# x turned by VectorE and a scratch array instead of TensorE, in a fused layer norm, scan and ternary feed-forward kernel

### Which function is being tuned?

```python
xn = _layernorm(x)                       # over the 256 values of a token, no scale, no shift
# branch 1: products with W_toP, W_U, W_F; a gated scan over the tokens of a sequence
pre = einsum('btd,dp->btp', xn, W_toP)
U   = einsum('btd,dpa->btpa', xn, W_U)
Fg  = sigmoid(einsum('btd,dp->btp', xn, W_F))
t   = (U * W_V).sum(-1) + pre
lam = sigmoid(einsum('btp,pr->btr', Fg, W_lam))
u_in = einsum('btp,pr->btr', t, B_mat)
s_t = lam_t * s_(t-1) + u_t              # per sequence, 64 states
h1  = einsum('btp,pd->btd', t + einsum('btr,rp->btp', s, C_mat), W_fromP)
# branch 2: two layers with ternary weights and a low-rank term
h   = bitlinear(xn, w_fc) + gate * (xn @ v.T @ fast_b.T @ u.T)
r   = maximum(h, 0.0)
out = x + h1 + bitlinear(r * r, w_proj)
```

### What was edited?

x and the output are laid out so that a partition holds four neighbouring tokens instead of tokens 128 apart. For every tile but the first, VectorE's transpose turns the normalized tokens in blocks of 32 by 32; four DMAs put the blocks into a scratch array in memory and a fifth brings them back as xT. ScalarE and VectorE then split xT from on-chip memory instead of from TensorE's result banks. TensorE keeps the turning of the first tile alone. Products that have tokens as their weights read every fourth token of t and q. The q_h cast of odd steps moves to ScalarE, fg_low from GpSimd to VectorE, and several operations move to other steps.

```diff
-    x_t = x.rearrange("b t d -> (b t) d").rearrange("(n c p) d -> n p c d", c=CH, p=P)
-    out_t = out.rearrange("b t d -> (b t) d").rearrange("(n c p) d -> n p c d", c=CH, p=P)
+    x_t = x.rearrange("b t d -> (b t) d").rearrange("(n p c) d -> n p c d", c=CH, p=P)
+    out_t = out.rearrange("b t d -> (b t) d").rearrange("(n p c) d -> n p c d", c=CH, p=P)
+
+    turned = nc.dram_tensor("turned", [2 * KD * 4, 32, 4, P], F32, kind="Internal").ap()
+    turned_out = turned.rearrange("(n k) r a f -> n a r k f", n=2)
+    turned_in = turned.rearrange("(n k b) r a f -> n (b r) k (a f)", n=2, k=KD)
+
+    def by_chunk(row):
+
+        return row.rearrange("p (m c) -> p c m", c=CH)
...
# sync engine
+            def place_x(i, k):
+                sp.wait_ge(xTl_done, at(i, KD, 0))
+                sp.wait_ge(blk_done, at(i, 1, 0))
+                for a in range(4):
+                    sp.dma_start(turned_out[k % 2, a], xblk[32 * a:32 * a + 32, :, :]).then_inc(blk_put, 16)
+                sp.wait_ge(blk_put, at(i, PUTS, 0))
+                sp.dma_start(xT[:, :, :], turned_in[k % 2]).then_inc(xT_moved, 16)
+
+            place_x(1, 1)
+
             def tile_steps(i, k):
+                store_and_load(i, k)
+                if not (isinstance(i, int) and i + 2 >= NT):
+                    place_x(i + 2, k + 2)
...
# GpSimd
-            def fg_low(i):
-
-                pool.wait_ge(fgh_done, at(i, 1, 1))
-                pool.wait_ge(decay_ready, at(i, 1, 0))
-                pool.tensor_tensor(fg_l[:, :], fg[:, :], fg_h[:, :], ALU.subtract).then_inc(fgl_done, 1)
...
# ScalarE
             def xT_high(i, k):
                 for half in range(KD):
-                    act.wait_ge(xT_ready, at(i, KD, half + 1))
+                    if is_tile(i, 0):
+                        act.wait_ge(xT_ready, half + 1)
+                        act.activation(by_chunk(xT_h[:, 0, half, :]), m_bank[half][:, :].rearrange("p (c m) -> p c m", c=CH),
+                                       ACT.Copy).then_inc(xTh_done, 1)
+                        continue
+                    act.wait_ge(xT_moved, at(i, 16, 0))
                     act.wait_ge(p_ready, at(i, H, -H))
-                    act.activation(xT_h[:, k % 2, half, :], m_bank[half][:, :], ACT.Copy).then_inc(xTh_done, 1)
+                    act.activation(xT_h[:, k % 2, half, :], xT[:, half, :], ACT.Copy).then_inc(xTh_done, 1)
...
             def relu(i, h):
                 act.wait_ge(p_ready, at(i, H, h + 1))
                 act.wait_ge(q_done, at(i, H, h - 1))
+                if h % 2:
+                    act.wait_ge(qh_odd_done, at(i, H // 2, h // 2))
...
                 act.activation(q_buf[:, h % QR, :], r_buf[:, h % 2, :], ACT.Square).then_inc(q_done, 1)
+                if h % 2:
+                    act.wait_ge(q_used, at(i, H, h + 1 - QR))
+                    act.activation(q_h[:, h % QR, :], r_buf[:, h % 2, :], ACT.Square).then_inc(qh_odd_done, 1)
...
-                    if h == 0:
+                    if h == (2 if is_tile(i, 0) else 0):
                         xT_high(i + 1, k + 1)
...
# VectorE
+            def turn_blocks(i):
+                dve.wait_ge(xn_done, at(i, CH, CH))
+                if not is_tile(i, 1):
+                    dve.wait_ge(blk_put, at(i, PUTS, -PUTS))
+                dve.transpose(xblk[:, :, :].rearrange("p g (s c) -> p g c s", c=CH),
+                              xn[:, :, :].rearrange("p c (g r) -> p g c r", r=32)).then_inc(blk_done, 1)
+
+            def fg_low(i):
+                dve.wait_ge(fgh_done, at(i, 1, 1))
+                dve.wait_ge(decay_ready, at(i, 1, 0))
+                dve.tensor_tensor(fg_l[:, :], fg[:, :], fg_h[:, :], ALU.subtract).then_inc(fgl_done, 1)
...
-                dve.tensor_copy(q_h[:, h % QR, :], q_buf[:, h % QR, :]).then_inc(qh_done, 1)
-                dve.wait_ge(qh_done, at(i, H, h + 1))
+                if h % 2:
+                    dve.wait_ge(qh_odd_done, at(i, H // 2, h // 2 + 1))
+                else:
+                    dve.tensor_copy(q_h[:, h % QR, :], q_buf[:, h % QR, :]).then_inc(qh_even_done, 1)
+                    dve.wait_ge(qh_even_done, at(i, H // 2, h // 2 + 1))
...
             def tile_steps(i, k):
...
                     if h == 0:
                         t_low(i)
-                    if h == 1 and not last:
+                    if h == (2 if is_tile(i, 0) else 0) and not last:
                         xT_low(i + 1, k + 1)
+                    if h == 1 and two_more:
+                        moments(i + 2, k + 2)
                     if h == 2 and not is_tile(i, 0):
                         y_scaled(i - 1)
                     if h == 2 and two_more:
-                        moments(i + 2, k + 2)
+                        guess(i + 2)
+                    if h == 3 and not last:
+                        fg_low(i + 1)
+                        z_low(i + 1, k + 1)
+                    if h == 4 and not is_tile(i, 0):
+                        add_residual(i - 1, k - 1)
                     if h == 4 and two_more:
-                        guess(i + 2)
-                    if h == 4 and not last:
-                        z_low(i + 1, k + 1)
+                        norm(i + 2, k + 2, range(CH))
                     if h == 5 and not last:
                         decay_sum(i + 1)
-                    if h == 5 and not is_tile(i, 0):
-                        add_residual(i - 1, k - 1)
+                    if h == 5 and two_more:
+                        turn_blocks(i + 2)
                     if h == 6 and not last:
                         scan(i + 1, k + 1)
-                    if h == 7 and two_more:
-                        norm(i + 2, k + 2, range(CH))
                     split_q(i, h)
...
# TensorE
             def uz_product(i, k):
                 pe.wait_ge(xTl_done, at(i, KD, KD))
+                pe.wait_ge(scan_done, at(i, 1, 0))
+                pe.wait_ge(zl_done, at(i, 1, 0))
...
-                    toks = slice(c * P, (c + 1) * P)
                     for n, (t, w) in enumerate(((t_h, wfrom_h), (t_h, wfrom_l), (t_l, wfrom_h))):
-                        pe.matmul(dst, t[:, toks], w[:, :], start=(c % 2 == 0 and n == 0), stop=False,
+                        pe.matmul(dst, by_chunk(t[:, :])[:, c], w[:, :], start=(c % 2 == 0 and n == 0), stop=False,
...
-                        ins = pe.matmul(dst, m[:, h % QR, c * P:(c + 1) * P], tern2[:, h, :], start=False,
+                        ins = pe.matmul(dst, by_chunk(m[:, h % QR, :])[:, c], tern2[:, h, :], start=False,
...
                     if not last:
-                        if h == 0:
-                            turn_x(i + 1)
                         if h == 2:
                             gate_product(i + 1, k + 1)
-                        if h == 3:
                             uz_product(i + 1, k + 1)
                         if h == 4:
                             decay_product(i + 1)
                         if h == 6:
                             t_product(i + 1, k + 1)
-                        if h == 7:
-                            c_product(i + 1)
...
                         project(i - 1, h - LAG + H)
+                    if h == 7 and not last:
+                        c_product(i + 1)
```

More of the change, by code:

```diff
@@ L41 @@
 LAG = 2
+PUTS = 4 * 16
 QR = 4
@@ L150, in build @@
         xn = sb("xn", [P, CH, D])
+        xblk = sb("xblk", [P, KD * 4, P])
+        xT = sb("xT", [P, KD, TOK])
         xT_h = sb("xT_h", [P, 2, KD, TOK], F32R)
@@ L213, in build @@
         xn_done = sem("xn_done")
+        blk_done = sem("blk_done")
+        blk_put = sem("blk_put")
+        xT_moved = sem("xT_moved")
         xT_ready = sem("xT_ready")
@@ L235, in build @@
         q_done = sem("q_done")
-        qh_done = sem("qh_done")
+        qh_even_done = sem("qh_even_done")
+        qh_odd_done = sem("qh_odd_done")
         ql_done = sem("ql_done")
@@ L295, in _, with store_and_load @@
                 sp.dma_start(xbuf[:, n, :, :], x_t[n]).then_inc(x_loaded[n], 16)
+            def place_x(i, k):
[6 more added lines that the diff above has]
+            place_x(1, 1)
             def tile_steps(i, k):
+                store_and_load(i, k)
+                if not (isinstance(i, int) and i + 2 >= NT):
+                    place_x(i + 2, k + 2)
+            def store_and_load(i, k):
                 if is_tile(i, 0):
@@ L383, in _ @@
                 pool.tensor_tensor(lo, of, hi, ALU.subtract).then_inc(split_lo, 1)
-            fg_low(0)
             moments_of(1)
             def tile_steps(i, k):
-                if not is_tile(i, NT - 1):
-                    fg_low(i + 1)
                 if not (isinstance(i, int) and i + 2 >= NT):
@@ L555, in norm @@
                 dve.wait_ge(rstd_done, at(i, 1, 1))
-                dve.wait_ge(xT_ready, at(i, KD, 0))
+                if is_tile(i, 1):
+                    dve.wait_ge(xT_ready, KD)
+                elif not is_tile(i, 0):
+                    dve.wait_ge(blk_done, at(i, 1, -1))
```

(17 more changed lines are left out.)

### What did one profiled run look like?

One profiled execution on the slowest core, in us unless ns is written; L12 is line 12 of the kernel. 1 busy time (PEld: TensorE's weight loads), 2 busy tenths in 40 slices (PEclk: granted clock), 3 DMA queues, 4 the chain that ended last, 5 costly groups with the idle time before them and its releaser, 6 DMA issues.

```text
span 832.2 us, 15341 instructions
## 1 busy us (share of the span) xinstructions
PE 802.6 (96%) x4752; PEld 693.0 (83%) x4752; DVE 661.9 (80%) x1232; ACT 490.6 (59%) x808; POOL 244.4 (29%) x753
## 2 busy tenths in 40 slices
PE   2699999999999999999999999999999999999997
PEld 2588888888888888888888888888888888888876
DVE  4868878877887877888887788787788888788774
ACT  3555666565665556566566566555656655655663
POOL 4431223332223333222333322333322233332200
PEclk9989999999999999999999999999999999999999
DMA  8000111101111110111110111111011111011001
GB/s 268 2 1 1 52 51 51 52 3 51 52 51 50 50 30 20 50 50 50 50 50 12 39 50 50 50 50 38 12 50 50 50 50 50 21 31 51 26 26 52
DMA packets 37949, 37.41 MB, mean 45 GB/s; under 512 B 2704, under 2 KB 37280, under 8 KB 37920
## 3 DMA queue, kind: packets, MB, share of 16 engines
q1 hardware_dynamic: 36000, 36.51, 14.1%
q10 hardware_dynamic: 1920, 0.54, 0.4%
HBM read 20.27 MB, written 16.78 MB: 45 GB/s over the span
## 4 chain that ended last, share of the span: by engine, by line
PE 94%; DVE 2%; issue 2%; POOL 1%; ACT 0%; DMA 0%; DVEq 0%
PE bank L826 29%; PE bank L818 28%; PE bank L755 16%; PE bank L819 7%; PE bank L807 6%; PE bank L768 4%; PE bank L797 1%; PE bank L788 1%; PE bank L787 1%; PE bank L798 1%; DVE sign L659 0%; DVE xn L558 0%; PE bank L876 0%; DVE s_row_inv L713 0%; DVE y_sb L609 0%
## 5 line engine op out<-in xcount | busy, mean ns | idle before, releaser
L446 ACT ACTIVATE r_buf<-bank,s 128x512 f32<-128x512 f32 x256 | 176.4, 689 | 293.0 <-PE bank L819 293.0
L826 PE MATMUL bank<-tern,q_h 128*128 128x256 f32 x1024 | 254.6, 283 | 0.8 <-DVE q_l L603 0.8
L826 PE MATMUL bank<-tern,q_l 128*128 128x256 f32 x1024 | 250.8, 279 | 0.0
L601 DVE CAST q_h<-q_buf 128x512 fp32r<-128x512 f32 x256 | 130.3, 509 | 138.2 <-ACT q_buf L452 136.9
L818 PE MATMUL bank<-xT_h,tern 128*128 128x512 f32 x512 | 202.4, 395 | 0.5 <-ACT low_st L495 0.5
L818 PE MATMUL bank<-xT_l,tern 128*128 128x512 f32 x512 | 202.8, 396 | 0.0
L826 PEld LDWEIGHTS bank<-tern,q_h 128*128 128x128 f32 x1024 | 192.6, 188 | 9.8 <-DVE q_l L603 1.0
L826 PEld LDWEIGHTS bank<-tern,q_l 128*128 128x128 f32 x1024 | 192.5, 188 | 8.5
L603 DVE TENSOR_TENSOR q_l<-q_buf,q_h 128x512 fp32r<-128x512 f32 x256 | 179.2, 700 | 8.8
L375 POOL TENSOR_TENSOR fg_l<-fg,fg_h 128x512 fp32r<-128x512 f32 x32 | 41.6, 1301 | 457.0 <-ACT fg_h L426 457.0
L452 ACT ACTIVATE q_buf<-r_buf 128x512 f32<-128x512 f32 x256 | 161.3, 630 | 10.9
(11 more groups left out here) (136 smaller groups left out, 1170.9 us busy)
## 6 DMA issues: line engine op xcount, KB each, us to landing
xbuf<-L_attn_x SPq DMA_DIRECT2D x32, 512.0 KB, 4.5
out<-obuf SPq DMA_DIRECT2D x31, 512.0 KB, 3.2
wfc_nat<-L_ffn_w_fc SPq DMA_DIRECT2D x1, 1024.0 KB, 11.8
wpj_nat<-L_ffn_w_proj SPq DMA_DIRECT2D x1, 1024.0 KB, 9.2
wu_nat<-L_attn_W_U SPq DMA_DIRECT2D x1, 512.0 KB, 8.6
out<-obuf SPq DMA_DIRECT2D x2, 256.0 KB, 2.2
wv_all<-L_attn_W_V ACTq DMA_DIRECT2D x1, 256.0 KB, 5.4
wtop_nat<-L_attn_W_toP ACTq DMA_DIRECT2D x1, 128.0 KB, 6.6
```

What stands on the lines that cost most here:

```text
L446: act.activation(r_buf[:, h % 2, :], p_bank[h % 2][:, :], ACT.Relu, scale=s1[:, h:h + 1]).then_inc(r_done, 1)
L601: dve.tensor_copy(q_h[:, h % QR, :], q_buf[:, h % QR, :]).then_inc(qh_done, 1)
L826: ins = pe.matmul(dst, m[:, h % QR, c * P:(c + 1) * P], tern2[:, h, :], start=False, stop=(h == H - 1 and m is q_l), skip_group_check=True)
```

### How long did it take before?

| | |
|---|---|
| time, median of 3 runs | 835.07 us (834.87 to 835.65) |
| the profiled execution's own time | 834.0 us |
| its span | 832.2 us |
| TensorE products, busy | 802.6 us (96%) |
| TensorE weight loads, busy | 693.0 us (83%) |
| VectorE, busy | 661.9 us (80%) |
| ScalarE, busy | 490.6 us (59%) |
| GpSimd, busy | 244.4 us (29%) |
| share of TensorE in the chain that ended last | 94% |
| mean granted TensorE clock | 0.993 |

### Faster or slower?

Run time went up by 26.9%.

The changed kernel takes 1059.62 us (median of 4 runs, 1057.58 to 1060.92) against 834.97 us before: a ratio of 1.2689, 95% interval 1.2666 to 1.2712, or 224.7 us more. The profiled execution took 1060.92 us, its span is 1059.1 us, and the mean granted TensorE clock is 0.991, as before (0.993): the clock is no part of the difference.

What follows compares the result with a forecast made beforehand. TensorE bounds the kernel before at 24.56 us a tile; products 6.5, passes 9.6, puts and get 7.7, split 1.9 make a 25.7 us round. That is 34 us more over 30 tiles: 869 us, 8 in 10 between 809 and 892.

Steps and rivals of the forecast that it cites:

- the list of what the change adds: Per tile: eight transposes leave TensorE's chain, and a longer way for x, 25.7 us against 24.56, takes their place.
- the 256-column products: TensorE's products in the way of x: 20 of them, each half of a 512-column product's 0.24 us.
- The saving: Eight transposes per tile leave TensorE's chain: at most 0.79 us a tile, 24 us over 31 tiles.
- The longer way for x: VectorE's transpose, four puts, one get, the split, then the next tile's gate product: 1.1 us more per tile.
- the round: x followed from one gate product to the next: 25.7 us against 24.56, so 34 us more over 30 tiles.
- 15 passes of 0.64 us: ScalarE's relu to z_high, then VectorE's z_low to the transpose: 9.6 us in all.
- the split and the gate and uz products: After the get: three split passes, 1.9 us, then gate and uz products, counted within 6.5 us of products.
- The puts and the get: x's trip through memory: puts at a store's 3.2 us, get at a load's 4.5 us, 7.7 together.
- The way to the other side: Puts and get under 6 us, round below TensorE's work, only the transposes' 24 us show: 811 us; faster 0.36.

### Why was the prediction wrong in size, though not in direction?

The prediction forecast slower, 869 us with 809 to 892 as its range, because x would take a way round that is longer than TensorE's work on a tile. The kernel is slower, at 1059.6 us, but by another cause. The one that was forecast lay hidden behind it; left alone it makes the kernel slower too (927.3 us with the other cause gone), so the direction is not mere luck.

**The main cause is the strided weight load.** project and from_product, which add a hidden block and t into the output, load tokens as weights, and the new layout makes them load every fourth float32 value. Such a load takes 326 ns instead of 188 and the loads start 0.233 us apart instead of 0.117, so a product of 256 columns no longer hides it. With this stride alone put into the kernel before, that kernel went from 834.5 to 1082.9 us, 248 us more; with the stride alone taken out of the changed kernel, the products stood 0.117 us apart again and the time fell from 1059.6 to 927.3 us.

**The step that failed: the list of what the change adds.** The prediction took the 256-column products at half of a 512-column one, 0.12 us, in both kernels, and did not price the new read pattern of the weights at all, though the diff shows it in two lines. A tile of TensorE's work, which it held at 24.56 us less the transposes, took 31.3. The two lines carry much of the chain: project alone was 29% of it before.

**The saving was about right.** Eight transposes of 0.79 us a tile were to give back 24 us. Compared with the kernel before with the stride alone, the changed kernel's steady tiles are 0.97 us shorter (31.27 us against 32.24). That the totals agree still better (248.3 us for the stride less 24.5 us is 223.8; 224.7 us was measured) is in part luck, since the changed kernel loses some 10 us in its start and first tiles, which the steady tiles happen to make up.

**The longer way for x was a true mechanism, but not the one that binds.** The prediction followed x once round, from one gate product over VectorE's transpose, the puts into memory, the get and the split to the next gate product, and had this round bind at 25.7 us a tile. In the changed kernel TensorE needs 31.3 us a tile and the round hides behind it: with the puts and gets left out for all tiles but one, the kernel still took 1060.8 us. With the stride alone gone the round does bind, at 27.4 us a tile and 927.3 us, which is above the forecast's range too. Two of its terms were short by 1.7 us together. VectorE's transpose takes 2.03 us; the prediction's 15 passes of 0.64 us do not say how much of them it is, but they come out if it counts as two, 1.28 us. And between the landing of x and from_product it had the split and the gate and uz products, 4.8 us; in the kernel without the stride this took 5.7 us (492.53 to 498.22), as VectorE's moments and its scaling of the output, which were left out, end 0.5 us after those products. The puts and the get were right only in sum: 7.7 us priced and 7.5 measured, with 3.95 us for the puts instead of 3.2, since four issues stand in a row, and 3.6 for the get instead of 4.5.

**The way to the other side was wrong too.** It said that if the trip were short, only the transposes' saving would show, at 811 us. With the stride gone and the trip gone, the kernel took 902.5 us. By its chain, VectorE's longer row of work ahead of its scan holds up the product with C_mat and then the next tile, at 26.0 us a tile; in 13 tiles a lower clock behind that wait adds 1.3 us more. No run with another order has tried this by itself. So there are three limits, one behind the other: 31.3 us of TensorE with strided weights, 27.4 us of the round, 26.0 us of the engines' new order, and all of them are above the 24.56 us of the kernel before.

### What carries over to other kernels?

When a layout changes, look first at the operand that is read most often, and at the step between the values it reads: a weight load of every fourth float32 value doubled the distance between 68 of the 76 products that have tokens as weights in a tile, and cost 248 us, ten times the 24 us that the transposes had taken. Let an engine that has time do the reordering once: relu reading its input in steps of four took no longer (680 ns, against 680 and 687 with a plain read), and it brought the time from 1059.6 to 929.0 us. And remove one limit only with a view of the next: a sum of removed work holds when TensorE is the only limit, while here a second and a third stood close behind it.

### What did the runs show of the hardware that was not expected?

- A weight load of 128 float32 columns took 188 ns from values side by side, 196 ns from every second value and 325 ns from every fourth. The first two are hidden behind a product of 256 columns (0.117 to 0.12 us between starts); the third is not (0.233 us). A product of 512 columns does hide it: in the changed kernel the first product of a group starts 0.23 us behind the 512-column one ahead of it (506.73 to 506.96), no later than a product with plain weights does.
- Reading every fourth value from a result bank cost ScalarE and VectorE nothing: relu took 680 ns, against 680 and 687 with a plain read, and VectorE's low part of t 683 ns, against 692 in the changed kernel.
- VectorE's transpose of 1,024 float32 values per partition took 2.03 us, 1.98 ns a value, where a two-input pass over 512 took 0.69 us, 1.35 ns a value. Its output is written in steps of four values; whether the step or the transpose costs this was not tried.
- The DMAs moved 69.9 MB in the changed kernel against 37.4 MB before, and this traffic slowed nothing while TensorE was the limit: 1059.6 us with the trips of x, 1060.8 us without all but one of them.
